# Edge sort on 128 partitions with 228 scattered columns, and the first 16 chunks' attention scores selected on the chip

### What is the reference?

```
x = x + segment_sum((layernorm(x) @ W)[src] * edge_weight, dst)            # first graph
x = x + ternary_ffn(layernorm(x))                                          # 1024 -> 512 -> 1024
# second graph, attention over the edges, 4 heads of 256:
z = einsum('ni,hif->nhf', layernorm(x), W1); el = z . a_l; er = z . a_r
e = leaky_relu(el[src] + er[dst]); m = segment_max(e, dst)
alpha = exp(e - m[dst]) / segment_sum(exp(e - m[dst]), dst)
x = x + segment_sum(alpha * z[src], dst)
x = x + mixture_of_experts(layernorm(x))                                   # 8 experts, top 2
```

### Which lines change?

The edges lie on 128 partitions in 313 columns, the last of which holds 64 edges and is filled up with edges without a place (NOWHERE). 228 columns are scattered, into three lists; 85 are placed by TensorE, 36 of them after the last tile. The loads of the sources and weights come after the loads of W. The lists are read from ScalarE's queue instead of SyncE's, and the wait for x moves from the end of the stage to the first addition into x. For the first 16 chunks el is not gathered: the row (source mod 128) is stored in the FFN stage and read back to all partitions, GpSimd makes a one-hot matrix of it, TensorE multiplies it with the table of scores in two parts, and VectorE picks the tile by a mask and a sum. The gathers begin with chunk 16.

```diff
-EP, EC = 125, 320
+FULL = N_EDGES // P
+REST = N_EDGES - FULL * P
+EC = FULL + 1
-LISTS = 4
+LISTS = 3
-PLACED = 124
-SCATTERED = EC - PLACED
+SCATTERED = 228
+PLACED = EC - SCATTERED
-LAST_PLACED = 26
+LAST_PLACED = 36
...
-            sp.dma_start(dst_i[e, :], rows(g.dst)).then_inc(dst_in, 16)
-            sp.dma_start(src_in[e, :], rows(g.src_in)).then_inc(edges_in, 16)
-            sp.dma_start(w_in[e, :], rows(g.edge_weight)).then_inc(edges_in, 16)
+            def load_edges(tile, edges, arrived):
+                sp.dma_start(tile[:, 0:FULL], edges[0:P * FULL].rearrange("(p c) -> p c", p=P)).then_inc(arrived, 16)
+                sp.dma_start(tile[0:REST, extra], edges[P * FULL:N_EDGES].rearrange("(p c) -> p c", c=1)).then_inc(arrived, 16)
+            load_edges(dst_i, g.dst, dst_in)
...
             load_tile(1)
+            load_edges(src_in, g.src_in, edges_in)
+            load_edges(w_in, g.edge_weight, edges_in)
...
-            for k in range(LISTS):
-                sp.wait_ge(scattered[k], 16 * (SCATTERED // LISTS))
-                sp.dma_start(list_of[k], g.lists[k].rearrange("(p t) k -> p t k", p=P)).then_inc(merged_in[k], 16)
-            sp.wait_ge(x_in, 32)
...
                 pool.indirect_dma_start(
-                    out=g.lists[k], out_offset=bass.IndirectOffsetOnAxis(ap=row_i[0:EP, c:c + 1], axis=0),
-                    in_=payload[0:EP, c, :], in_offset=None).then_inc(scattered[k], 16)
+                    out=g.lists[k], out_offset=bass.IndirectOffsetOnAxis(ap=row_i[:, c:c + 1], axis=0),
+                    in_=payload[:, c, :], in_offset=None).then_inc(scattered[k], 16)
...
+            act.wait_ge(lists_clear, 16 * LISTS)
+            act.wait_ge(z_ready, 2 * NT)
+            act.wait_ge(xn_ready, NT)
+            act.wait_ge(raw_used, len(chunks))
+            for k in range(2):
+                act.wait_ge(stored[k], 16 * (NT // 2))
+            for k in range(LISTS):
+                act.wait_ge(scattered[k], 16 * (SCATTERED // LISTS))
+                s_.dma_start(list_of[k], g.lists[k].rearrange("(p t) k -> p t k", p=P)).then_inc(merged_in[k], 16)
...
+                    if isinstance(it.i, int) and it.i == 0:
+                        dve.wait_ge(g.x_in, 32)
...
+            with nc.allow_non_contiguous_dma(reason="one batch of chunks"):
+                sp.dma_start(g.first_rows.rearrange("n p -> p n"), g.first_row[:]).then_inc(first_stored, 16)
             sp.wait_ge(t1_ready, 1)
             sp.dma_start(b2, g.b2.partition_broadcast(P)).then_inc(late_in, 16)
             sp.dma_start(gain2, g.ln2_g.partition_broadcast(P)).then_inc(late_in, 16)
+            sp.wait_ge(t2_ready, 1)
+            sp.wait_ge(first_stored, 16)
+            sp.dma_start(g.spare[:, 0:BATCH * P], g.first_rows.rearrange("n p -> (n p)").partition_broadcast(P)).then_inc(g.first_in, 16)
...
+            q.iota(lane[:], pattern=[[0, 1]], base=0, channel_multiplier=1,
+                   allow_small_or_imprecise_dtypes=True).then_inc(lane_ready, 1)
+            pool.wait_ge(lane_ready, 1)
+            pool.wait_ge(g.first_in, 16)
+            q.tensor_scalar(of_row[:], rows_of, lane[:, 0:1], None, ALU.is_equal).then_inc(row_ready, 1)
...
-            for n in range(NE):
+            for n in range(BATCH, NE):
                 at_least(pool, taken, n - EL_LEAD)
...
             pe.wait_ge(scores_done, 1)
+            pe.wait_ge(row_ready, 1)
+            pe.wait_ge(table_ready, 1)
+            for k, (first, end) in enumerate(PARTS):
+                for n in range(first, end):
+                    at = (n - first) * NT * HEADS
+                    for m in range(2):
+                        mm = t.matmul(masked[:, k, at:at + NT * HEADS], of_row[:, n * P:(n + 1) * P],
+                                      table[:, m].rearrange("p t h -> p (t h)"), start=m == 0, stop=m == 1)
+                mm.then_inc(first_ready, 1)
...
+            for k, (first, end) in enumerate(PARTS):
+                dve.wait_ge(first_ready, k + 1)
+                scored = masked[:, k, 0:(end - first) * NT * HEADS].rearrange("p (n t h) -> p n t h", t=NT, h=HEADS)
+                st.link(v.tensor_tensor(scored, scored,
+                                        of_tile[:, first:end, :].unsqueeze(3).to_broadcast([P, end - first, NT, HEADS]), ALU.mult))
+                st.link(v.tensor_reduce(g.edge_el[:, first:end, :], scored.rearrange("p n t h -> p n h t"), AX.X, ALU.add))
```

More of the change, by code:

```diff
@@ L36 @@
 DEEP = 8
-NOWHERE = 1 << 20
+ABSENT = 1 << 20
+NOWHERE = 1 << 23
 EXPERTS = 8
@@ L222, in stage_sort_and_project @@
         counts, placed = a.psum("edge_counts", [P, HALF]), a.psum("placed", [P, 3, HALF])
-        dst_in, edges_in, att_in = sem("dst_in"), sem("edges_in"), sem("att_in")
+        absent_ready, dst_in, edges_in, att_in = sem("absent_ready"), sem("dst_in"), sem("edges_in"), sem("att_in")
         w_raw_in = [sem(f"w_raw_in{k}") for k in range(KD // 2)]
@@ L230, in stage_sort_and_project @@
                                      "z_copied").split())
-        (w_high, w_low, zeros_ready, lists_clear, pool_ready, iotas_ready, rows_ready, merge_used, in_row_ready, counted, v_done, x_in,
+        (w_high, w_low, zeros_ready, lists_clear, pool_ready, iotas_ready, rows_ready, merge_used, in_row_ready, counted, v_done,
          pads_ready, abs_ready, sums_ready, quant_ready, quant_turned, quant_kept, to_row_ready, apart_ready,
          to_col_ready, placed_used) = (sem(n) for n in (
-             "w_high w_low zeros_ready lists_clear pool_ready iotas_ready rows_ready merge_used in_row_ready counted v_done x_all_in "
+             "w_high w_low zeros_ready lists_clear pool_ready iotas_ready rows_ready merge_used in_row_ready counted v_done "
              "x_pads_ready abs_ready sums_ready quant_ready quant_turned quant_kept to_row_ready apart_ready "
@@ L246, in stage_sort_and_project @@
         SUMS, QUANTS, SCORES = 0, 8, 16
-        e = slice(0, EP)
+        e = slice(0, P)
+        extra = slice(FULL, EC)
+        assert SCATTERED <= FULL and SCATTERED % LISTS == 0 and REST % 32 == 0
         def tile_of(s, lag):
@@ L255, in _ @@
         def _(sp):
-            rows = lambda t: t.rearrange("(p c) -> p c", p=EP)
-            sp.dma_start(dst_i[e, :], rows(g.dst)).then_inc(dst_in, 16)
-            sp.dma_start(src_in[e, :], rows(g.src_in)).then_inc(edges_in, 16)
-            sp.dma_start(w_in[e, :], rows(g.edge_weight)).then_inc(edges_in, 16)
+            def load_edges(tile, edges, arrived):
+                sp.dma_start(tile[:, 0:FULL], edges[0:P * FULL].rearrange("(p c) -> p c", p=P)).then_inc(arrived, 16)
+                sp.dma_start(tile[0:REST, extra], edges[P * FULL:N_EDGES].rearrange("(p c) -> p c", c=1)).then_inc(arrived, 16)
+            load_edges(dst_i, g.dst, dst_in)
             def load_chunk(n):
@@ L295, in _ @@
             sp.wait_ge(lo_ready, NT)
-            sp.dma_start(g.x_all[:, 0:NT - 1, :], g.x[0:(NT - 1) * P, :].rearrange("(t p) d -> p t d", p=P)).then_inc(x_in, 16)
+            sp.dma_start(g.x_all[:, 0:NT - 1, :], g.x[0:(NT - 1) * P, :].rearrange("(t p) d -> p t d", p=P)).then_inc(g.x_in, 16)
             sp.wait_ge(pads_ready, 1)
[L298 to L302, removed]
-            for k in range(LISTS):
-                sp.wait_ge(scattered[k], 16 * (SCATTERED // LISTS))
-                sp.dma_start(list_of[k], g.lists[k].rearrange("(p t) k -> p t k", p=P)).then_inc(merged_in[k], 16)
-            sp.wait_ge(x_in, 32)
+            sp.dma_start(g.x_all[0:LAST, NT - 1, :], g.x[(NT - 1) * P:N_NODES, :]).then_inc(g.x_in, 16)
         @block.gpsimd
@@ L475, in _ @@
             st = Steps(dve, v_done)
+            v.memset(dst_i[REST:P, extra], NOWHERE).then_inc(absent_ready, 1)
+            v.memset(src_in[REST:P, extra], 0).then_inc(absent_ready, 1)
+            v.memset(w_in[REST:P, extra], 0.0).then_inc(absent_ready, 1)
             v.memset(payload[:, :, 3], 0.0)
-            dve.wait_ge(dst_in, 16)
+            dve.wait_ge(absent_ready, 3)
+            dve.wait_ge(dst_in, 32)
             st.link(v.tensor_scalar(bucket_i[e], dst_i[e], 7, None, ALU.arith_shift_right))
@@ L521, in places @@
                 late = slice(SCATTERED, EC)
-                dve.wait_ge(edges_in, 32)
+                dve.wait_ge(edges_in, 64)
                 v.tensor_copy(payload[e, :, 2], w_in[e])
@@ L525, in places @@
                 dve.wait_ge(in_row_ready, 1)
+                dve.wait_ge(v_done, st.n)
+                st.done(v.scalar_tensor_tensor(out=place_i[e, extra], in0=bucket[e, extra], scalar=-float(NT),
+                                               in1=place_i[e, extra], op0=ALU.add, op1=ALU.max))
                 st.done(v.scalar_tensor_tensor(out=payload[e, :, 1], in0=bucket[e], scalar=-float(P),
@@ L552, in to_rows @@
                     at_least(dve, placed_used, j - RING + 1)
-                    v.scalar_tensor_tensor(out=to_row[e, j % RING], in0=iota_r[e].unsqueeze(1).to_broadcast([EP, 4, P]),
```

(40 more changed lines are left out.)

### What did one profiled run look like?

One profiled execution on the slowest core, in us unless ns is written; L12 is line 12 of the kernel. 1 busy time (PEld: TensorE's weight loads), 2 busy tenths in 40 slices (PEclk: granted clock), 3 DMA queues, 4 the chain that ended last, 5 costly groups with the idle time before them and its releaser, 6 DMA issues. The chain is left out here.

```text
span 3109.8 us, 48053 instructions
## 1 busy us (share of the span) xinstructions
PE 2696.4 (87%) x13037; PEld 2130.3 (69%) x13037; DVE 2361.6 (76%) x4660; ACT 1689.5 (54%) x3377; POOL 1713.2 (55%) x1473
## 2 busy tenths in 40 slices
PE   4999959989998998488788879999999699499997
PEld 3788735445555776356666658888888588488886
DVE  8556758888887677266566669999999886687785
ACT  3555645555554635133222238888888554366664
POOL 1788857777773490665555525666667222033432
PEclk9999979999999999798888889999999899599999
DMA  5333489998970022010101139999999553678886
GB/s 186 105 103 102 128 318 342 331 322 322 320 250 21 1 102 90 15 22 15 22 16 22 16 114 328 333 335 335 332 329 335 207 190 136 247 210 231 230 232 162
DMA packets 197482, 579.74 MB, mean 186 GB/s; under 512 B 47819, under 2 KB 57410, under 8 KB 196174
## 3 DMA queue, kind: packets, MB, share of 16 engines
q0 software_dynamic: 135040, 408.55, 40.5%
q1 hardware_dynamic: 62286, 169.29, 15.7%
HBM read 513.25 MB, written 84.95 MB: 192 GB/s over the span
## 5 line engine op out<-in xcount | busy, mean ns | idle before, releaser
L668 POOL DMA_INDIRECT g_rows<-z_rows,edge_src x368 | 416.3, 1131 | 260.9 <-PE g_sums L1548 120.1
L1158 POOL DMA_INDIRECT shared<-el_rows,edge_src x352 | 336.1, 955 | 296.7 <-DVE t_largest L1404 144.7
L668 POOL DMA_INDIRECT g_rows<-z_rows,g_present x336 | 367.8, 1095 | 143.9 <-issue 95.5
L1552 PE MATMUL g_sums<-g_rows,g_share 128*128 128x256 f32 x1760 | 427.6, 390 | 3.9 <-ACT g_share L1527 3.8
L740 PE MATMUL g_sums<-g_rows,g_share 128*128 128x512 f32 x704 | 348.1, 619 | 20.9 <-DMA g_rows<-z_rows,edge_src 20.9
L1404 DVE TENSOR_REDUCE t_largest<-t_masked 128x4 f32<-128x512 f32 x352 | 234.6, 685 | 156.8 <-PE t_masked L1244 105.9
L1552 PEld LDWEIGHTS g_sums<-g_rows,g_share 128*128 128x128 f32 x1760 | 321.6, 191 | 43.6 <-ACT g_share L1527 4.9
L721 ACT ACTIVATE g_scaled_hi<-g_rows,edge_weight_sorted 128x1024 fp32r<-128x1024 f32 x176 | 201.7, 1146 | 247.1 <-issue 202.4
L333 POOL DMA_INDIRECT edge_list<-payload,row_i x196 | 262.1, 1337 | 124.3 <-issue 117.3
L767 DVE SCALAR_TENSOR_TENSOR g_scaled_lo<-g_rows,edge_weight_sorted,g_scaled_hi 128x1024 fp32r<-128x1024 f32 x176 | 224.8, 1277 | 84.2 <-ACT g_scaled_hi L721 73.7
L1242 PE MATMUL t_masked<-t_never,t_apart 128*128 128x512 f32 x352 | 158.9, 452 | 98.2 <-DVE t_largest L1404 71.6
(11 more groups left out here) (416 smaller groups left out, 7478.8 us busy)
## 6 DMA issues: line engine op xcount, KB each, us to landing
e_raw<-in_L_ffn_rw_dram SPq DMA_DIRECT2D x28, 1024.0 KB
g_place_of<-place_rows SPq DMA_DIRECT2D x44, 256.0 KB
z_rows<-z_zout SPq DMA_DIRECT2D x20, 512.0 KB
x_rows<-x_all SPq DMA_DIRECT2D x20, 512.0 KB
z_rows<-t_zout SPq DMA_DIRECT2D x20, 512.0 KB
s_x<-x_rows SPq DMA_DIRECT2D x20, 512.0 KB
xn_rows<-s_rows SPq DMA_DIRECT2D x10, 1024.0 KB
z_x<-in_x_dram SPq DMA_DIRECT2D x19, 512.0 KB
```

What stands on the lines that cost most here:

```text
L668: pool.indirect_dma_start(out=r.rows[:, slot, :], out_offset=None, in_=table, in_offset=bass.IndirectOffsetOnAxis(ap=(present if skips els ...
L1158: q.indirect_dma_start(out=g.edge_el[:, n, :], out_offset=None, in_=g.el, in_offset=bass.IndirectOffsetOnAxis(ap=g.src[:, n:n + 1], axis=0 ...
L1552: t.matmul(sums[:, it.buf(2), h // 2, h % 2 * HF:(h % 2 + 1) * HF], share[:, it.buf(2), n, :], r.rows[:, it.buf(DEEP) * GT + q, h * HF:(h ...
```

### How fast was the old version?

| | |
|---|---|
| timed, median of 3 | 3121.66 us |
| profiled execution, its own time | 3111.54 us |
| its span in the trace | 3109.8 us |
| TensorE, weight loads | 2696.4 us (87%), 2130.3 us (69%) |
| VectorE, ScalarE, GpSimd | 76%, 54%, 55% |
| mean granted clock | 0.937 of full speed |
| sort stage, 100 to 372 us | TensorE 266.2 of 272 us busy, GpSimd 220.2, VectorE 177.2, ScalarE 153.4 |
| its end, 372 to 409 us | TensorE 22.2 of 37 us, 357 GB/s moved |
| attention, 1245 to 1300 us | TensorE 18.2 of 55 us, GpSimd 36.8 |
| attention, 1400 to 1500 us | TensorE 80.9 of 100 us, VectorE 61.6, GpSimd 60.7 |

### What was predicted before the run?

The prediction took GpSimd's unbroken scatters to pace the sort stage and its first gather burst to delay attention's first mask. It summed 3121.7 - 12 - 17 + 1 to about 3093 us and predicted 3092 us, range 3065 to 3128.

### What happened to the run time?

Change in run time: +6.2%.

The changed kernel takes 3316.43 us (median of ten runs), the kernel before 3118.27 us beside it (ten runs): ratio 1.0615, 95% interval 1.0579 to 1.0651. Nine of the ten lie between 3282 and 3329 us; one took 6077.56 us, and no trace shows where that one lost its time. The profiled execution took 3320.92 us.

A forecast was written before the change was run, and what follows sets the result against it.

The forecast's parts named there:

- 228 columns at 1.43 us end near 391 us: Sort stage, GpSimd: a scatter on 128 partitions saves 0.24 us of 1.67 us, so 228 columns end about as now.
- The steps before the tail lose 34 us, and the tail ends near 380: Sort stage, TensorE: 49 fewer columns before the last 36 save 34 us; those 36 end near 380 instead of 399.5 us.
- The first gather starts 12 us earlier: End of sort stage: first graph's first gather starts near 404 instead of 416.1 us, a gain of 12 us.
- The shorter hand-over: Sort stage, scatters to first gather: three lists on a free queue land near 399 us and merge in 5 us.
- The way to the other side: a scatter costs 1.19 us on any number of partitions, 3147 us: Sort stage rival: 228 columns at 1.67 us end at 445 us, first gather 42 us later; slower overall given 0.11.
- The attention stage gains 17 us: Attention stage: first GpSimd burst, 25 gathers instead of 41, ends 20 us earlier; new work costs some 8 us; net 17 us.
- The 4-byte store may cost 1 to 2 us: FFN stage: the added 4-byte store may cost 1 to 2 us, entered in the sum as 1 us.

### Why was the prediction wrong?

**The cause, outright.** With 128 rows a GpSimd scatter is short enough to be issued every 1.32 us, and at that pace the other engines hardly issue instructions: TensorE ran 53 matmuls instead of 761 between 200 and 350 us, and its products of the first stage, z, were ready 212 us after GpSimd had finished its scatters. Put in order of pace, with 128 rows and 228 columns unless said (the first gather is that of the first graph, in us from the span's start):

| scatters | one per | matmuls, 200 to 350 us | first gather | time (before in the same session) |
|---|---|---|---|---|
| the change | 1.32 us | 53 | 626.6 | 3316.4 (3118.3) |
| memset of 100 after each | 1.48 us | 129 | 561.8 | 3284.6 (3129.6) |
| memset of 600 after every fourth | 1.56 us | 743 | 431.9 | 3144.2 (3129.6) |
| kernel before, 125 rows, 196 columns | 1.67 us | 761 | 416.1 | 3118.3 |
| the change, 125 rows | 1.70 us | 720 | 463.5 | 3161.7 (3133.0) |
| memset of 400 after each | 1.74 us | 721 | 473.8 | 3179.3 (3133.0) |

The strongest evidence is the last row: with 228 memsets added to GpSimd the loss against the kernel before shrank from 198 us to 46 us. What inside the chip is short is not settled. It isn't DMA bandwidth (6% busy in the stall). It isn't GpSimd's issuing alone either: after the last scatter, over at 364 us, TensorE kept its slow pace until 385 us, with GpSimd waiting and the DMA engines idle, as if a backlog were worked off; nothing shows of what. The 128 rows were not tried against 125 at the same fast pace.

**"228 columns at 1.43 us end near 391 us."** The direction was right: 128 partitions do make a scatter cheaper, 0.96 us against 1.19 us, as the gathers of the same 16 bytes suggested. The size was off because the 1.67 us per column of before were scaled down by the shorter scatter alone. They held delays beside VectorE too (mean 1.34 us against a median of 1.19). With VectorE mostly standing still these vanished (0.965 us mean, 0.959 us median), and they came back where it worked (1.07 us mean, 0.965 us median, with the memset of 400 after each scatter). So the scatters came every 1.32 us and ended at 364 us.
The Trainium skill, on the page SBUF — State Buffer, section "SBUF: two separate sides", states that GpSimd can't write its descriptors while a two-port VectorE operation holds the shared ports; the means and medians just given agree in direction, though no run here isolates the port. The Trainium skill, on the page DMA: Bandwidth & Descriptors, section "Why a DMA increments its semaphore by 16 and not by 1", states that a transfer takes the largest number of engines up to 16 that divides its rows. The packets of the traces agree: a scatter of 125 rows has five packets of 400 bytes (25 rows of 16 bytes each), with eleven of 100 bytes beside them, and one of 128 rows sixteen of 128 bytes (either has sixteen more of 4 bytes).

**"The steps before the tail lose 34 us, and the tail ends near 380."** This step failed: after giving up 39 placed columns TensorE was to be done at 380 us. It took the pace of TensorE, VectorE and ScalarE as given and put the effect of faster scatters on them at nothing. In the changed kernel the last placed column started at 616 us. Where the scatters were slow enough, the step itself holds: with scatters on 125 rows the last placed column ended at 375 us instead of 399.5, and with the 400-element memset at 376.

**"The first gather starts 12 us earlier."** It started 210 us later. The shorter hand-over is real: from the last scatter's start to the first gather it took 26.1 us before and 16.5 us with gaps after every fourth scatter (415.4 to 431.9), where the forecast had 13. It was never worth its 10 us, since without the stall 228 columns need longer than 196 did.

**"The way to the other side: a scatter costs 1.19 us on any number of partitions, 3147 us."** It named the right instruction and the wrong mechanism. A slower scatter was what helped: with the scatters cut to 125 rows (the edges of the other three left out), at 1.18 us each, the kernel took 3161.7 us, and with the fast ones 3316.4 us.

**"The attention stage gains 17 us."** Alone on the old sort stage this part took 16 us off the timed runs, ratio 0.995. The reading behind it was that the first mask waits for the end of GpSimd's first burst of gathers, and that looks like a sign of the same stall. In the kernel before, ScalarE does nothing from 1272.3 to 1297.2 us, though the matmuls that its next copy reads were over at 1276.7, while 128-row gathers go out every 1.26 us until 1293.4 (timeline of the kernel before):

```profile
1275.65 1.01 PE L1232 MATMUL t_row_bank<-ident,t_el_parts 128*32 128x128 f32 x4 [15.60 <-DVE t_el_parts L1398]
...
1297.23 0.57 ACT L1306 CAST t_el_rows<-t_row_bank 32x512 fp32r<-32x512 f32 x1 [24.89 <-DMA edge_list<-payload,row_i]
```

The releaser named in the last line can't be meant, as the scatters into edge_list had long landed. In the changed kernel, whose burst has 25 gathers (chunks 16 to 40) until 1494.5, ScalarE's next cast comes at 1494.82. The prediction shortened that burst in the attention stage, and did not see that the sort stage was about to be turned into a burst of 228. Timeline of the kernel after:

```profile
1493.52 0.94 POOL L1200 DMA_INDIRECT shared<-el_rows,edge_src  x1 [0.30 <-issue]
...
1494.82 1.01 ACT L1321 CAST t_hi<-t_turned 128x1024 fp32r<-128x1024 f32 x1 [10.67 <-remote]
```

That these 10 to 25 us are the same stall is argued from the timing; no run slowed the gathers.

**"The 4-byte store may cost 1 to 2 us."** The FFN, from its first statistics to attention's first turning, grew from 213.6 to 226.1 us. TensorE's first product there waits 17.2 us for the shifts instead of 8.8 us (waits of the kernel after, then of before):

```profile
PE f_h L895 <- DVE f_shift_parts L1034: 17.2, 1, 17.2
```

```profile
PE f_h L868 <- DVE f_shift_parts L1007: 8.8, 1, 8.8
```

These 8 us have two halves. The last of the small loads that the shifts need, issued right before the store, landed 8.4 us after its issue instead of 4.3 us; the store is the likely cause of this half, but it wasn't run by itself. Then two VectorE operations on 4 and 8 elements per partition took 2.33 and 2.26 us instead of 0.16 and 0.17 us: they now ran beside two multiplications of GpSimd (4.64 us together, begun 0.03 us before the first of them), while in the kernel before they were over when GpSimd's began. So the step was mis-sized, at 1 us in the sum against 9 us where the attention part ran alone.

### What carries over to other kernels?

An engine's pace is not given when its neighbour is made faster: before a GpSimd stream of indirect DMAs is shortened, look in the same trace for places where such a stream already runs without gaps, and see whether the others stand still there. If matmuls of one sum come microseconds apart with "issue" as the only reason while GpSimd issues DMAs back to back, put gaps between those DMAs first; here gaps of half a microsecond brought the engines back. And balance columns between engines at the pace that leaves the others running, not at the shortest time of one instruction: none of the kernels with 228 scattered columns was faster than the kernel before, while the attention part alone was (3116.7 against 3133.0 us).

### What did the runs show of the hardware?

Indirect DMAs of 128 rows of 16 bytes, one per 1.32 us for 300 us, slowed the issue on TensorE to one product per 2.80 us, with ScalarE and VectorE standing up to 83 us at a time. It lasted some 21 us beyond the last scatter, while no DMA traffic was left. The stall set in 57 us after the first scatter (first at about 119 us), was partial at 1.48 us per scatter, short at 1.56 us and absent at 1.67 us and more, whether the gap was a memset or a longer scatter. GpSimd's own memsets were held up as well in the partial case; two of them waited 0.78 and 0.89 us on "remote".
